# Relation weights applied to two parts at once, picked rows scaled in place in PSUM

**Profiler page.** One profiled execution on the slowest core, in us unless ns is written; L12 is line 12 of the kernel. 1 busy time (PEld: TensorE's weight loads), 2 busy tenths in 40 slices (PEclk: granted clock), 3 DMA queues, 4 the chain that ended last, 5 costly groups with the idle time before them and its releaser, 6 DMA issues.

```text
span 2355.2 us, 65574 instructions
## 1 busy us (share of the span) xinstructions
PE 2111.9 (90%) x21504; PEld 1376.0 (58%) x21504; DVE 1962.3 (83%) x5366; ACT 1061.8 (45%) x2463; POOL 753.8 (32%) x757
## 2 busy tenths in 40 slices
PE   7589999998999996899994899999999799999992
PEld 6456666666444444455452367777774377777772
DVE  7699999995898896878788588888884488888885
ACT  0177777773000001000013656666665466666664
POOL 1101111110000000000002077777772277777770
PEclk9769999999999998999996999999999899999995
DMA  3024444446888883678732543333444433343331
GB/s 103 21 97 192 191 191 191 191 179 262 299 272 264 266 269 127 210 240 252 239 116 80 203 102 99 100 99 98 98 98 146 140 90 99 99 100 100 98 84 55
DMA packets 124399, 362.60 MB, mean 154 GB/s; under 512 B 46290, under 2 KB 54204, under 8 KB 122524
## 3 DMA queue, kind: packets, MB, share of 16 engines
q1 hardware_dynamic: 93340, 315.68, 39.3%
q0 software_dynamic: 21104, 43.69, 8.1%
q10 hardware_dynamic: 9872, 2.15, 0.5%
HBM read 251.73 MB, written 109.71 MB: 153 GB/s over the span
## 4 chain that ended last, share of the span: by engine, by line
PE 51%; DVE 27%; issue 17%; DVEq 2%; ACT 2%; POOL 0%; DMA 0%; ACTq 0%; POOLq 0%
PE pc L1830 19%; DVE kept L1420 8%; PE pb L1840 6%; PE pa L1817 5%; PE pb L1845 5%; PE pa L2047 4%; PE pw L1915 2%; DVE kept L1487 2%; PE pb L1915 2%; DVE kept L1415 2%; PE pa L1987 2%; DVE kept L1545 2%; DVE kept L1499 1%; DVE kept L1551 1%; DVEq L1420 1%
## 5 line engine op out<-in xcount | busy, mean ns | idle before, releaser
L708 POOL DMA_INDIRECT kept<-rel_table,big x640 | 652.9, 1020 | 361.1 <-issue 191.7
L2047 PE MATMUL pa<-big,g 128*128 128x448 f16 x2744 | 543.2, 355 | 4.8 <-issue 4.8
L1830 PE MATMUL pc<-dis,hT 128*128 128x448 f16 x2304 | 463.0, 356 | 3.9 <-DVE hT L1226 3.9
L2047 PEld LDWEIGHTS pa<-big,g 128*128 128x128 f16 x2744 | 263.4, 99 | 238.6 <-issue 11.9
L779 ACT ACTIVATE g<-pa,big 128x128 f32<-128x128 f32 x1024 | 278.2, 382 | 275.8 <-PE pa L1817 261.5
L1830 PEld LDWEIGHTS pc<-dis,hT 128*128 128x128 f16 x2304 | 216.4, 98 | 207.9 <-issue 6.1
L1219 DVE TENSOR_SCALAR dis<-iota,big 128x448 f16<-128x448 f16 x1152 | 327.5, 347 | 0.3 <-PE pc L1830 0.3
L1420 DVE TENSOR_SCALAR kept<-iota,kept 128x196 f16<-128x196 f16 x1568 | 317.6, 274 | 0.0
L1987 PE MATMUL pa<-big,g 128*128 128x448 f16 x1372 | 315.8, 353 | 0.8 <-POOL big L731 0.8
L1226 DVE TENSOR_TENSOR hT<-g,hT 128x512 f16<-128x512 f32 (+1 forms) x384 | 201.3, 550 | 107.6 <-ACT hT L779 107.5
L779 ACT ACTIVATE big<-pw 128x784 f32 (+2 forms) x245 | 190.6, 778 | 88.0 <-PE pw L2004 40.3
(11 more groups left out here) (288 smaller groups left out, 2611.4 us busy)
## 6 DMA issues: line engine op xcount, KB each, us to landing
big<-a_dram SPq DMA_DIRECT2D x196, 784.0 KB, 4.3
a_dram<-big SPq DMA_DIRECT2D x14, 5488.0 KB, 15.2
big<-list_dram SPq DMA_DIRECT2D x128, 288.0 KB
rel_table<-big SPq DMA_DIRECT2D x98, 256.0 KB, 2.0
kept<-rel_table,big POOLq DMA_INDIRECT x640
big<-rec_dram SPq DMA_DIRECT2D x128, 30.5 KB
out<-big SPq DMA_DIRECT2D x6, 448.0 KB
rec_dram<-kept ACTq DMA_DIRECT2D x64, 30.5 KB, 2.9
```

The lines of the kernel that those rows point to most:

```text
L708: pool.indirect_dma_start(out=part_rows[:, at.q * OT + t, :], out_offset=None, in_=rel_tables[d], in_offset=bass.IndirectOffsetOnAxis(ap=r ...
L1830: mm = pe.matmul(pc[:, at.s, 0:KEYS], picks_kept[:, at.s, half, t, :], keys_hot[:, at.s, t, :], start=(t == 0 and half == 0), stop=(t == B ...
L2047: mm = pe.matmul(pa[:, s, 0:GB], g16[:, half, h, :], a_blocks[:, s, h, :], start=(h == 0 and half == 0), stop=(h == NODE_TILES - 1 and hal ...
```

**Timings so far.**

| what | value |
|---|---|
| time, median of 3 runs (lowest, highest) | 2360.25 us (2357.38, 2360.59) |
| profiled execution, time | 2357.04 us |
| profiled execution, span | 2355.2 us |
| busy: PE, DVE, ACT, POOL | 90%, 83%, 45%, 32% |
| L1830 (sums by relation) in the chain that ended last | 19% |
| L1840 and L1845 (window products) in that chain | 6% and 5% |
| granted TensorE clock, mean | 0.952 |

**Task.**

```python
def _rgcn_conv(x, src, dst, edge_type, edge_weight, W, root, bias):
    xj = x[src]
    m = jnp.zeros((xj.shape[0], W.shape[2]), dtype=x.dtype)
    for r in range(W.shape[0]):
        mask = (edge_type == r).astype(x.dtype)[:, None]
        m = m + mask * (xj @ W[r])
    m = m * edge_weight[:, None]
    out = jax.ops.segment_sum(m, dst, num_segments=x.shape[0])
    return out + x @ root + bias
...
h = jax.nn.relu(_rgcn_conv(x, src, dst, edge_type, ew, W1, root1, b1))
h = _rgcn_conv(h, src, dst, edge_type, ew, W2, root2, b2)
```

**Patch.** The four weight products are done once for two parts, over 2 x 112 columns, in the step that closes the odd part; the windows of a pair lie side by side in one bank, and relation sums now have four buffers instead of two. VectorE adds a window one step later than before (part r-4 instead of r-3 in its count). The picked rows are scaled where they lie in PSUM: ScalarE reads and writes the same bank, the two halves are made from it, and picking into a bank waits for the low half (`low_made`) of the part before, where it waited for the scaled copy (`weighed`). The record of a later part is loaded when the gathered rows have been used, not when the window is summed.

```diff
@@ -227,8 +227,9 @@
         rows_all = of_kept(SLOTS * F)
         hot_all = of_kept(1024)
         work = of_kept(2 * CN)
-        src_i = of_kept(TILES).bitcast(I32)
-        off_f = of_kept(TILES)
+        off_src = of_kept(2 * TILES)
+        src_i = off_src[:, 0:TILES].bitcast(I32)
+        off_f = off_src[:, TILES:2 * TILES]
         rel_i = sb("rel_i", [P, TILES], I32)
         dst_f = sb("dst_f", [P, TILES])
         w_f = sb("w_f", [P, TILES])
@@ -370,13 +371,11 @@
         at = BT * KEYS
         whots = dis[:, at:at + 2 * OT * WIN].rearrange("p (s t n) -> p s t n", s=2, t=OT)
         at += 2 * OT * WIN
-        sums = dis[:, at:at + 2 * KEYS].rearrange("p (s n) -> p s n", s=2)
+        sums = [summed_at[:, 0:2 * KEYS].rearrange("p (s n) -> p s n", s=2) for summed_at in (dis[:, at:], off_src)]
         at += 2 * KEYS
         assert at <= NODES
         g16_all = g16[:, :, :, :].rearrange("p a t f -> p (a t f)")
         x_parts = g16_all[:, 0:2 * BUCKETS * F].rearrange("p (a t f) -> p a t f", a=2, t=BUCKETS)
-        at = 2 * BUCKETS * F
-        weighed = g16_all[:, at:at + 2 * BT * F].bitcast(F32).rearrange("p (t f) -> p t f", f=F)
         at = (CHUNKS - 3) * CN
         picks_kept = hT[:, at:at + 2 * BT * F].bitcast(F16).rearrange("p (s a t f) -> p s a t f", s=2, a=2, t=BT)
@@ -434,6 +433,16 @@
             return min(CT, BUCKETS - c * CT)
         X_CHUNKS = -(-BUCKETS // CT)
+
+        def window_of(at):
+
+            return pb[:, at.q // 2, at.s * WIN:(at.s + 1) * WIN]
+
+        def bank_of_picks(u):
+            return pa[:, u, :] if u < 2 else pw[:, 0, :]
+
+        def weighed_tiles(u):
+            return bank_of_picks(u)[:, 0:len(BANKED[u]) * F].rearrange("p (t f) -> p t f", f=F)
         gcn = Ring(sem, "gcn", weighted=False)
@@ -617,7 +626,7 @@
                 sp.wait_ge(hops.picks_made, at.count(1, PARTS * d + 1))
                 sp.dma_start(lists[:, at.s, :], list_of[bass.ds(c, 1), :].to_broadcast([P, BT * P]))\
                   .then_inc(hops.list_landed[at.s], 16)
-                sp.wait_ge(hops.window_summed, at.count(1, PARTS * d + 1))
+                sp.wait_ge(hops.rows_used, at.count(1, PARTS * d + 1))
                 sp.dma_start(recs[:, at.q, :], rec_dram[:, bass.ds(c, 1), :].rearrange("p a n -> p (a n)"))\
                   .then_inc(hops.rec_landed[at.q], 16)
@@ -969,22 +978,18 @@
                     act.wait_ge(x1_ready, c + 1)
                     act.activation(x_parts[:, 0, tiles, :], xres[:, tiles, :], ACT.Copy, scale=scale).then_inc(x_high, 1)
-            def bank_of_picks(u):
-                return pa[:, u, :] if u < 2 else pw[:, 0, :]
-
             def weigh(d, at, u):
                 act.wait_ge(hops.picked, at.count(BANKS, BANKS * (PARTS * d + 2) + u + 1))
-                act.wait_ge(hops.low_made, at.count(BANKS, BANKS * PARTS * d + u + 1))
                 for t in BANKED[u]:
-                    a = activation(weighed[:, t, :], bank_of_picks(u)[:, (t % 4) * P:(t % 4 + 1) * P], ACT.Copy,
-                                   scale=recs[:, at.q, 3 * ST + t:3 * ST + t + 1])
+                    picked = bank_of_picks(u)[:, (t % 4) * P:(t % 4 + 1) * P]
+                    a = activation(picked, picked, ACT.Copy, scale=recs[:, at.q, 3 * ST + t:3 * ST + t + 1])
                 a.then_inc(hops.weighed, 1)
             def keep_high(d, at, u):
                 tiles = slice(BANKED[u][0], BANKED[u][-1] + 1)
                 act.wait_ge(hops.weighed, at.count(BANKS, BANKS * (PARTS * d + 1) + u + 1))
-                activation(picks_kept[:, at.s, 0, tiles, :], weighed[:, tiles, :], ACT.Copy).then_inc(hops.high_made, 1)
+                activation(picks_kept[:, at.s, 0, tiles, :], weighed_tiles(u), ACT.Copy).then_inc(hops.high_made, 1)
             def keep_picks(d, at):
@@ -998,8 +1003,8 @@
             def keep_sums(d, at):
                 act.wait_ge(hops.keyed, at.count(1, PARTS * d + 3))
-                act.wait_ge(hops.window_summed, at.count(1, PARTS * d + 3))
-                activation(sums[:, at.s, :], pc[:, at.s, 0:KEYS], ACT.Copy, scale=unscale).then_inc(hops.sums_kept, 1)
+                act.wait_ge(hops.window_summed, at.count(1, PARTS * d + 1))
+                activation(sums[at.q // 2][:, at.s, :], pc[:, at.s, 0:KEYS], ACT.Copy, scale=unscale).then_inc(hops.sums_kept, 1)
             def act_parts(d, late):
@@ -1078,7 +1083,7 @@
             v.sem_inc(block_scaled, 2)
             v.sem_inc(rank_kept, 2)
             v.sem_inc(slots_made, 1)
-            v.sem_inc(hops.window_added, 2)
+            v.sem_inc(hops.window_added, 4)
             v.sem_inc(hops.picks_made, 2)
             v.sem_inc(hops.low_made, BANKS)
             for ring in (gcn, rel):
@@ -1223,7 +1228,7 @@
             def keep_low(d, at, u):
                 tiles = slice(BANKED[u][0], BANKED[u][-1] + 1)
                 v.wait_ge(hops.high_made, at.count(BANKS, BANKS * PARTS * d + u + 1))
-                v.tensor_tensor(picks_kept[:, at.s, 1, tiles, :], weighed[:, tiles, :], picks_kept[:, at.s, 0, tiles, :],
+                v.tensor_tensor(picks_kept[:, at.s, 1, tiles, :], weighed_tiles(u), picks_kept[:, at.s, 0, tiles, :],
                                 ALU.subtract).then_inc(hops.low_made, 1)
             def make_hots(d, at):
@@ -1237,19 +1242,19 @@
             def add_window(d, at, first):
                 nodes = acc[:, bass.ds(first, WIN)]
                 v.wait_ge(hops.window_summed, at.count(1, PARTS * d + 5))
-                v.wait_ge(hops.window_added, at.count(1, PARTS * d + 2))
-                v.tensor_tensor(nodes, nodes, pb[:, at.s, 0:WIN], ALU.add).then_inc(hops.window_added, 1)
+                v.wait_ge(hops.window_added, at.count(1, PARTS * d + 4))
+                v.tensor_tensor(nodes, nodes, window_of(at), ALU.add).then_inc(hops.window_added, 1)
             def first_of(at):
                 return v.value_load(first_i[0:1, bass.ds(at.count(1, 0), 1)], min_val=0, max_val=N_NODES - 1)
             def part_step(d, at, first, whole=False):
-                i = at.ahead if whole else 3
+                i = at.ahead if whole else 4
                 if i + 1 < PARTS or not whole:
                     make_picks(d, at.back(-1))
-                if i >= 3:
-                    add_window(d, at.back(3), first)
+                if i >= 4:
+                    add_window(d, at.back(4), first)
                 if i < PARTS or not whole:
                     make_keys(d, at, range(0, BT // 2))
                     keep_low(d, at, 0)
@@ -1265,23 +1270,23 @@
                 def single(i):
                     at = Step(0, i)
-                    part_step(d, at, first_of(at.back(3)) if i >= 3 else None, whole=True)
+                    part_step(d, at, first_of(at.back(4)) if i >= 4 else None, whole=True)
                 for i in range(DEPTH + 2):
                     single(i)
                 with v.Fori(1, (LATE - 2) // DEPTH) as c4:
                     steps_of = [Step(c4, r + 2) for r in range(DEPTH)]
-                    firsts = [first_of(at.back(3)) for at in steps_of]
+                    firsts = [first_of(at.back(4)) for at in steps_of]
                     for at, first in zip(steps_of, firsts):
                         part_step(d, at, first)
-                for i in range(LATE, PARTS + 3):
+                for i in range(LATE, PARTS + 4):
                     single(i)
                     if i >= PARTS:
-                        v.wait_ge(hops.window_added, LATE + PARTS * d + 2)
+                        v.wait_ge(hops.window_added, LATE + PARTS * d + 4)
                         early(i - PARTS)
-                for c in range(3, EARLY):
+                for c in range(4, EARLY):
                     early(c)
-                v.wait_ge(hops.window_added, PARTS * (d + 1) + 2)
+                v.wait_ge(hops.window_added, PARTS * (d + 1) + 4)
             def aggregate_wide(ring, n, weighted):
                 done = GROUPS * n
@@ -1808,8 +1813,8 @@
                 pe.wait_ge(hops.picks_made, at.count(1, PARTS * d + 3))
                 for u in range(BANKS):
-                    pe.wait_ge(hops.weighed, at.count(BANKS, BANKS * PARTS * d + u + 1))
-                    bank = pa[:, u, :] if u < 2 else pw[:, 0, :]
+                    pe.wait_ge(hops.low_made, at.count(BANKS, BANKS * PARTS * d + u + 1))
+                    bank = bank_of_picks(u)
                     for t in BANKED[u]:
                         for half in range(2):
                             for a in range(4):
@@ -1833,18 +1838,22 @@
             def close_window(d, at):
-                pe.wait_ge(hops.window_added, at.count(1, PARTS * d + 1))
+                if at.s == 0:
+                    pe.wait_ge(hops.window_added, at.count(1, PARTS * d + 2))
                 pe.wait_ge(hops.hots_made, at.count(1, PARTS * d + 1))
                 pe.wait_ge(hops.rows_landed[at.q], at.uses(DEPTH, 16 * OT, 16 * OT * (PARTS // DEPTH * d + 1)))
                 for t in range(OT):
```

(13 more changed lines are left out.)

**Effect.** New time over old: 0.9941, so faster.

The changed kernel takes 2345.1 us, median of 4 runs (2343.37 to 2346.92), against 2360.42 us for the kernel before (2357.38 to 2360.77): ratio 0.9941, 95% interval 0.9926 to 0.9955. That is 15.3 us less by the medians. Of the two profiled executions, the spans differ by 11.3 us (2355.2 and 2343.9); the profiled one of the kernel before, 2357.04 us, was quicker than the four above, that of the kernel after, 2345.68 us, a little slower than its median, so their difference is on the small side.

A forecast was written before the change was run, and what follows sets the result against it. The prediction took TensorE to bound the part steps; 24 us removed, less 13 to 16 us given back by picks waiting for low halves, was summed as about -11 us: 2349 us, 8 in 10 between 2333 and 2364 us.

The forecast's parts named there:

- That the step is bound by TensorE: Part steps: each starts 6.62 us after the one before, TensorE without idle time inside it.
- The time removed: Weight products of two parts: 1.98 us becomes 1.6 us, removing 0.38 us from two parts, 24 us over 128 steps.
- the spacing of 448-column products: Weight products: instructions of 448 columns stand about 0.37 us apart, so one of 224 columns takes 0.19 us.
- the 0.99 us that a part's weight products were said to take: Eight weight instructions of a step, from their start to the next pick: 0.99 us, 1.98 us for two parts.
- a short step: The step of a pair without weight products: about 5.63 us, not under about 5.85 us with the wait for low halves.
- The wait of the next pick for the low halves: Next pick of bank 1 waits for its low half: 0.2 to 0.25 us a pair back, 13 to 16 us in all.
- The gathers: GpSimd: five of 1.32 us a step, 6.6 us, some 12 us ahead; enough for about 12 us gain a layer.
- The sum: Whole kernel: removed time less what the waits give back, about -11 us, to 2349 us.
- The rival: ScalarE's PSUM-to-PSUM scaling costs 0.1 us more per tile, chain grows 0.8 us, near 2383 us; slower by over 0.2%: 0.18.

**Why the prediction was right, and where its terms were off.**

The main cause of the measured outcome: a step was bound by TensorE, and for the relation weights of two parts eight f32 instructions of 224 columns take 1.62 us to the next pick where sixteen of 112 columns in one stretch take 1.88. With the products of a pair together but 112 columns wide, the kernel took 2363.5 us, against 2345.1 us for the change and 2359.1 to 2360.4 us before. With the in-place scaling alone it took 2360.0 us, within 0.2% of before.

**That the step is bound by TensorE: right.** TensorE's work in a pair of steps fell by 0.26 us and its waits grew by 0.11, and a pair went from 13.25 to about 13.10 us. The relation loops of the two layers became 4.9 and 5.9 us shorter; in the second, the pairs before the change averaged 13.27 us.

**The time removed, forecast at 0.38 us from a pair of steps, 24 us in all: too large.** An instruction of 224 columns takes 0.19 us, as the spacing of 448-column products had said. The error was in the 0.99 us that a part's weight products were said to take. Of these 0.1 us belong to the pick that follows, whatever stands ahead of it: row products take 1.10 us to other f32 work and 1.19 to a pick, narrow weight products 0.89 us to other work and 0.985 to a pick, wide ones 1.53 and 1.62. A pair has two picks before and after the change, so one of these 0.1 us is not saved, and a short step is 6.62 - 0.89 = 5.73 us, not 5.63. What is removed is 2 x 1.10 + 2 x 0.985 = 4.17 us against 1.19 + 1.10 + 1.62 = 3.91 us, 0.26 us a pair, 16 to 17 us over 64 pairs.

**The wait of the next pick for the low halves, forecast at 0.2 to 0.25 us a pair: it exists and is smaller.** From the pick after a short step to the relation sums it takes 1.21 us instead of 1.12, and 0.02 us more in the other step: 0.11 us a pair, 7 us in all. Only about 0.05 us of it is the wait that was forecast, for VectorE's low half of the second bank. The rest, 0.04 us in the short step and the 0.02 us of the other, are stops of 0.1 to 0.2 us in the third bank in some of the steps, which were in no forecast. With the low half of the second bank made two key one-hots earlier its wait is gone, but there are more such stops and the pairs stay at 13.08 to 13.12 us (2342.8 us). With picks that wait for the SBUF copy the short steps have none, and the others have them still (1.14 us). What makes them is open.

**The gathers, forecast to allow about 12 us a layer at 6.6 us a step: right as a limit, but their length was taken as fixed.** It is not: the change itself shortens them, from 1.019 to 0.974 us. With the pairing but the SBUF buffer, a gather was 1.052 us, 6.76 us a step, TensorE waited for gathered rows, and the kernel took 2351.0 us, 6 us more than the change; with one gather of five left out as well it took 2338.4 us. The in-place scaling, which gains nothing alone, is thus what lets the pairing pay in full. The reason lies in VectorE's operand: when ScalarE again wrote and read the SBUF buffer and only VectorE's subtraction read PSUM, the gathers were 0.969 us and the time 2345.3 us. The Trainium skill, in "SBUF — State Buffer", section "Who interferes with whom", says that a VectorE instruction with two SBUF inputs contends with a GpSimd instruction that reads SBUF, as its second input comes through a shared read interface; the trace agrees, since with one input in PSUM each gather is 59 ns shorter in the unpaired kernel and 83 ns in the paired one, and with two SBUF inputs it is the gathers that overlap the subtraction that are longer than the others (1.04 against 1.00 us, and 1.10 against 1.01). The same section infers that `tensor_tensor` leaves descriptor generation alone; here the gathers, which GpSimd issues with row numbers from SBUF, were lengthened, and the measurement decides.

**The sum, forecast at -11 us: measured -15.3 us by the medians, -11.3 us by the two profiles, inside the range.** Its terms as stated, 24 us less 13 to 16, give -8 to -11 us. That it came out near is in part luck: two errors of opposite sign met, 7 us too much removed and 6 to 9 us too much given back. Two terms were not in it. The second pick of each layer waits for the first part's low halves, 1 us a layer. And 2.4 us of TensorE's idle time between the layers vanished. That idle time was there in all kernels with 112-column products (2.4, 2.5 and 3.0 us) and in none with 224-column ones, whose program is 512 executed matmul instructions shorter and whose instruction queue moved 47 packets instead of 48. That it is the loading of instructions is a guess that no run tested.

**The rival, ScalarE 0.1 us slower from PSUM to PSUM, 2383 us: it did not happen.** A scaling took 356 ns in the mean where it took 382. The price was also too low by its own terms: a short step of 6.6 us and a long one of 7.23 make a pair of 13.83 us against 13.24, 38 us over 64 pairs, which is near 2398 us.

**What to carry to other kernels.**

An f32 instruction of 112 columns starts 0.11 us after the last, one of 224 columns 0.19 us, so two that share their weights are worth joining where TensorE bounds the step. When the time of a group is read as its start to the start of the next one, part of it may belong to the next, and it stays when the group goes: look at what each group takes in front of different followers. When one engine's step is shortened, look at the next slowest with its waits taken out (here GpSimd, 5 x 1.32 us against a step of 6.62), and ask whether the new step drains its lead before the loop ends. An operand moved from SBUF to PSUM can pay on another engine than the one that reads it.

**What the runs showed of the hardware.**

- GpSimd's gathers depend on what VectorE reads: mean 1.019 us with VectorE's subtraction on two SBUF inputs, 0.960 with one in PSUM (products unpaired); 1.052 against 0.969 with pairing. The subtraction itself takes 0.685 us either way.
- A pick (72 f16 products of 32 rows each) starts about 0.1 us later behind f32 products than other work does: wide weight products took 1.62 us to it, and 1.53 us both to f16 relation sums and to other f32 products. So it is not the change from f32 to f16; which property of the pick it is, no run separates.
- ScalarE's scaling of 128x128 f32 from PSUM into PSUM takes 356 ns in the mean, into SBUF 382 ns.
